# A recurrent kernel's start reordered: block 0 in two unequal transfers, the first gating weight on two queues, new orders on VectorE and ScalarE

**Profiler page.** One profiled execution on the slowest core, in us unless ns is written; L12 is line 12 of the kernel. 1 busy time (PEld: TensorE's weight loads), 2 busy tenths in 40 slices (PEclk: granted clock), 3 DMA queues, 4 the chain that ended last, 5 costly groups with the idle time before them and its releaser, 6 DMA issues. The chain is left out here.

```text
span 1156.0 us, 65953 instructions
## 1 busy us (share of the span) xinstructions
PE 1141.1 (99%) x29092; PEld 907.9 (79%) x29092; DVE 729.1 (63%) x2834; ACT 506.3 (44%) x1545; POOL 770.0 (67%) x637
## 2 busy tenths in 40 slices
PE   7999999999999999999999999999999999999998
PEld 4578888888888888888888888888888888888875
DVE  6766666666666666666666666666666666665543
ACT  2444444445444445444445444445444445444431
POOL 1687666777666777667777667777667777667731
PEclk8999999999999999999999999999999999999999
DMA  9412222222222222222222222222222222211111
GB/s 202 77 49 68 60 60 71 69 61 65 63 56 72 69 55 71 61 58 72 70 58 67 63 54 73 68 57 72 60 56 73 70 59 68 60 29 40 40 40 48
DMA packets 148909, 74.60 MB, mean 65 GB/s; under 512 B 15884, under 2 KB 147088, under 8 KB 148624
## 3 DMA queue, kind: packets, MB, share of 16 engines
q1 hardware_dynamic: 147672, 69.16, 24.8%
q10 hardware_dynamic: 952, 1.23, 0.4%
HBM read 36.77 MB, written 33.55 MB: 61 GB/s over the span
## 5 line engine op out<-in xcount | busy, mean ns | idle before, releaser
L886 PE MATMUL z<-wh_sb,h_t 128*32 128x128 f32 x16384 | 555.0, 273 | 2.2 <-DVE h_t L626 1.0
L886 PEld LDWEIGHTS z<-wh_sb,h_t 128*32 128x32 f32 x16384 | 494.3, 110 | 74.5 <-issue 9.3
L626 DVE STREAM_TRANSPOSE h_t<-h_r 128x64 f32<-128x64 f32 x1024 | 190.3, 224 | 406.8 <-ACT h_r L313 406.7
L313 ACT ACTIVATE h_r<-z 128x64 f32<-128x64 f32 x1024 | 173.6, 221 | 581.0 <-PE z L886 577.7
L404 POOL TENSOR_TENSOR x_lo<-x_s,x_hi 128x512 f16<-128x512 f32 x124 | 144.4, 1165 | 179.4 <-ACT x_s L330 179.4
L400 POOL TENSOR_TENSOR x_t<-yd,x_t 128x512 f32<-128x512 f32 x128 | 163.7, 1279 | 111.5 <-DVE yd L570 111.4
L810 PE MATMUL y_ps<-xs_hi,w_hi 128*32 128x512 f16 x2176 | 225.1, 379 | 0.0
L421 POOL TENSOR_TENSOR o_t<-h_t,x_t 128x512 f32<-128x512 f32 x127 | 161.7, 1285 | 76.4 <-DVE h_t L626 67.9
L810 PE MATMUL xw_ps<-x_hi,wx_hi 128*32 128x512 f16 x1984 | 211.5, 379 | 0.0
L810 PE MATMUL xw_ps<-x_hi,wx_lo 128*32 128x512 f16 x1984 | 211.5, 379 | 0.0
L810 PE MATMUL xw_ps<-x_lo,wx_hi 128*32 128x512 f16 x1984 | 211.5, 379 | 0.0
(11 more groups left out here) (87 smaller groups left out, 889.9 us busy)
## 6 DMA issues: line engine op xcount, KB each, us to landing
out_dram<-o_r SPq DMA_DIRECT2D x508, 64.0 KB, 1.8
x_in<-in_x_dram SPq DMA_DIRECT2D x448, 64.0 KB, 2.3
x_in<-in_x_dram SPq DMA_DIRECT2D x12, 256.0 KB, 6.9
x_in<-in_x_dram SPq DMA_DIRECT2D x8, 128.0 KB, 6.7
w_sb<-in_L_cond_weight_dram ACTq DMA_DIRECT2D x4, 256.0 KB, 6.6
wx_sb<-in_L_cond_Wx_dram SPq DMA_DIRECT2D x4, 256.0 KB, 7.4
wh_sb<-in_L_cond_Wh_dram SPq DMA_DIRECT2D x4, 256.0 KB, 6.4
out_dram<-o_r SPq DMA_DIRECT2D x3, 48.0 KB
```

The costliest lines, as they stand in the source:

```text
L313: nc.scalar.activation(h_r[:, t % 2, at:at + PW], z[t % 2][:, at:at + PW], ACT.Tanh).then_inc(h_done, 1)
L626: nc.vector.transpose(h_t[:, t, PC * part:PC * part + PC].rearrange("p c b -> p (c b)"), h_r[:, t % 2, PW * part:PW * part + PW]).then_inc ...
L886: mm = nc.tensor.matmul(z[t % 2][G * j:G * j + G, 0:128], h_t[:, (t - 1) % STEPS, k], wh_sb[:, k, 128 * j:128 * j + 128], start=False, sto ...
```

**Starting point.**

| | us |
|---|---|
| median of 3 runs | 1157.79 |
| the profiled execution's own time | 1157.98 |
| its span | 1156.0 |
| TensorE busy | 1141.1 (99%) |
| VectorE busy | 729.1 (63%) |
| ScalarE busy | 506.3 (44%) |
| GpSimd busy | 770.0 (67%) |

**Task.**

```python
ys  = cond * 512 ** -0.5
d   = rsqrt(einsum('bi,io->bo', ys * ys, W0 * W0) + 1e-8)
x1  = x + einsum('bsi,io->bso', x * ys[:, None, :], W0) * d[:, None, :]
xw  = x1 @ Wx + b
h_t = tanh(xw_t + h_(t-1) @ Wh)          # h_0 = cond, 512 steps
out = x1 + h
```

**Change tried.** Block 0 of x comes in two transfers of 4 and 12 steps (before: 8 and 8). Two quarters of W0 are issued on SyncE's queue between them, and two remain on ScalarE's queue. The warm-up matmuls read xs[:, 0] (float32, cleared by GpSimd) in place of a float16 tile. y of block 0 is computed for four steps, then for twelve. On VectorE the maxima of W0, the scaling of y, the maximum of block 1 and the scales of W0 are interleaved in another order, the scales of Wx come after the first seed, and the maximum of block 2 is taken by quarters, three of them in window 0, where the steps that follow from it come later. On ScalarE the biases of block 0 and the high halves of block 1 alternate differently. On TensorE the sum for the scale of block 1 comes after five parts of xw, all parts of xw come before the scale of Wx, six of the twelve passes of y_chunk(1, 0) come before that scale, and the other six are the first fill of window 0.

```diff
@@ -18,6 +18,8 @@
 QT = 4
 NQ = STEPS // QT
 HALF = STEPS // 2
+
+FIRST = [(0, QT), (QT, STEPS)]
 PARTS = 2
 PC = NC // PARTS
 PW = PC * G
@@ -90,7 +92,6 @@
         bias_t = sb("bias_t", [128, NC, G])
 
         ones = sb("ones", [128, G], BF16)
-        warm = sb("warm", [128, 512], F16)
         wtop_c = sb("wtop_c", [128, 3, G])
         wtop_r = sb("wtop_r", [128, 3, G])
         wtop = sb("wtop", [128, 3], BF16)
@@ -216,7 +217,7 @@
 
         def maxed(m):
 
-            return m if m <= 2 else 2 + HALF + STEPS * (m - 3)
+            return m if m <= 1 else 1 + NQ if m == 2 else 1 + NQ + HALF + STEPS * (m - 3)
 
         block = ctx.enter_context(nc.Block())
 
@@ -251,17 +252,21 @@
                     sp.dma_start(out_rows[j][:, start:start + QT, :],
                                  o_r[G * j:G * j + G, q]).then_inc(o_stored[q], DMA)
 
-            for half in range(2):
-                at = HALF * half
+            def load_first(i):
+                a, b = FIRST[i]
                 for j in range(NJ):
-                    sp.dma_start(x_in[G * j:G * j + G, 0, at:at + HALF],
-                                 x_rows[j][:, at:at + HALF, :]).then_inc(x_half[half], DMA)
+                    sp.dma_start(x_in[G * j:G * j + G, 0, a:b], x_rows[j][:, a:b, :]).then_inc(x_first[i], DMA)
+
+            load_first(0)
+            for j in range(NJ // 2):
+                sp.dma_start(w0_sb[G * j:G * j + G], weight_rows(w0)[j]).then_inc(w0_in, DMA)
+            load_first(1)
             sp.wait_ge(bias_clear, 1)
             sp.dma_start(bias_r[0:128:G, :], bias.rearrange("(j c) -> j c", j=NJ)).then_inc(bias_in, DMA)
 
-            sp.wait_ge(x_half[0], NJ * DMA)
+            sp.wait_ge(w0_in, NJ * DMA)
             load(1)
-            sp.wait_ge(x_half[1], NJ * DMA)
+            sp.wait_ge(x_first[1], NJ * DMA)
             for j in range(NJ):
                 sp.dma_start(wx_sb[G * j:G * j + G], weight_rows(wx)[j]).then_inc(wx_in, DMA)
             sp.wait_ge(x_loaded[1], NJ * DMA)
@@ -291,7 +296,7 @@
         @block.scalar
         def _(act):
             act.dma_start(cond_r[:, :], cond_rows).then_inc(cond_in, DMA)
-            for j in range(NJ):
+            for j in range(NJ // 2, NJ):
                 act.dma_start(w0_sb[G * j:G * j + G], weight_rows(w0)[j]).then_inc(w0_in, DMA)
             act.wait_ge(probe_clear, 1)
             nc.scalar.activation(table_probe[:, 0:1], table_probe[:, 0:1], ACT.Sqrt).then_inc(probe_rooted, 1)
@@ -365,14 +370,14 @@
             for k in range(NC):
                 high_w(0, w0_sb, w0_hi, k, w0_hi_done)
             act.wait_ge(bias_done, 1)
+            add_bias(0, 0)
             xs_high(1, 0)
             xs_high(1, 1)
-            add_bias(0, 0)
             add_bias(0, 1)
+            add_bias(0, 2)
             xs_high(1, 2)
-            add_bias(0, 2)
+            add_bias(0, 3)
             xs_high(1, 3)
-            add_bias(0, 3)
             for k in range(2):
                 high_w(2, wx_sb, wx_hi, k, wx_hi_done)
                 scaled_wx(k)
@@ -387,7 +392,7 @@
 
         @block.gpsimd
         def _(pool):
-            nc.gpsimd.memset(warm[:, :], 0.0).then_inc(warm_clear, 1)
+            nc.gpsimd.memset(xs[:, 0], 0.0).then_inc(warm_clear, 1)
 
             def w_low(w_hi, w_lo, k, hi_done, lo_done):
                 pool.wait_ge(hi_done, 2 * k + 2)
@@ -472,8 +477,8 @@
         def _(dve):
             def turn_x(m, q):
                 if m == 0:
-                    if q % 2 == 0:
-                        dve.wait_ge(x_half[q // 2], NJ * DMA)
+                    if q < len(FIRST):
+                        dve.wait_ge(x_first[q], NJ * DMA)
                 elif q == 0:
                     wait_loaded(dve, m)
                     after(dve, x1_done, NC * (m - 1))
@@ -493,6 +498,13 @@
                     wait_loaded(dve, m)
                     dve.wait_ge(xtop_folded, m - 1)
                 nc.vector.tensor_reduce(xmax[:, t:t + 2], x_in[:, m % NX, t:t + 2, :], AXIS.X, ALU.max,
+                                        apply_absolute_value=True).then_inc(x_maxed, 1)
+
+            def max_quarter(m, q):
+                if q == 0:
+                    wait_loaded(dve, m)
+                    dve.wait_ge(xtop_folded, m - 1)
+                nc.vector.tensor_reduce(xmax[:, QT * q:QT * q + QT], x_in[:, m % NX, QT * q:QT * q + QT], AXIS.X, ALU.max,
                                         apply_absolute_value=True).then_inc(x_maxed, 1)
 
             def max_block(m):
@@ -637,22 +649,27 @@
                         turn_out(n, 2)
                     if live(nxt) and t in (11, 12, 13, 14):
                         turn_xwb(nxt, t - 11)
+
+                    if n == 0 and t < NQ - 1:
+                        max_quarter(2, t + 1)
                     if live(ahead):
-                        if t == 0:
+                        if n == 0 and t == 2:
+                            top_fold(ahead)
+                        if t == (3 if n == 0 else 0):
                             top_spread(ahead)
-                        if t == 1:
+                        if t == (4 if n == 0 else 1):
                             top_done(ahead)
-                        if t == 3:
+                        if t == (6 if n == 0 else 3):
                             top_hold(ahead)
-                        if t == 4:
+                        if t == (6 if n == 0 else 4):
                             top_power(ahead)
-                        if t == 5:
+                        if t == (7 if n == 0 else 5):
                             x1_up_of(ahead)
-                        if t == 6:
+                        if t == (7 if n == 0 else 6):
                             ys_scale(ahead)
-                        if t == 7:
+                        if t == (8 if n == 0 else 7):
                             dem_scale(ahead)
-                        if t == 8:
+                        if t == (9 if n == 0 else 8):
                             xw_down_of(ahead)
                     if live(far) and t == 15:
                         top_fold(far)
@@ -674,12 +691,11 @@
             dve.wait_ge(tops_clear, 3)
             nc.vector.tensor_reduce(wtop_c[:, 1, 0:1], ys_flat, AXIS.X, ALU.max, apply_absolute_value=True).then_inc(wtop_step, 1)
 
-            def scale_x0(half, c):
+            def scale_x0(i, c):
+                a, b = FIRST[i]
                 if c == 0:
-                    dve.wait_ge(x_turned, 2 * half + 2)
-                at = HALF * half
-                nc.vector.tensor_tensor(xs0[:, c, at:at + HALF], x_t[:, 0, c, at:at + HALF],
-                                        ys[:, c:c + 1, :].broadcast_to([128, HALF, B]),
+                    dve.wait_ge(x_turned, b // QT)
+                nc.vector.tensor_tensor(xs0[:, c, a:b], x_t[:, 0, c, a:b], ys[:, c:c + 1, :].broadcast_to([128, b - a, B]),
                                         ALU.mult).then_inc(xs0_done, 1)
 
             def top_w0(k):
@@ -727,19 +743,16 @@
                 nc.vector.tensor_tensor(out[:, :], a[:, :], b[:, :], ALU.mult).then_inc(dem_step, 1)
 
             turn_x(0, 0)
-            turn_x(0, 1)
             for c in range(NC):
                 scale_x0(0, c)
-            for k in range(NC):
-                top_w0(k)
+            top_w0(0)
+            for q in range(1, NQ):
+                turn_x(0, q)
+            for c in range(NC):
+                scale_x0(1, c)
             dve.wait_ge(dem_summed, 1)
             nc.vector.tensor_scalar(dem_s[:, :], sum_ps[:, 0:128], EPS, None, ALU.add).then_inc(dem_step, 1)
-            top_turn(0, 2, wtop_step, 1 + NC)
-            turn_x(0, 2)
-            top_groups(0, 2, wtop_step, 2 + NC)
-            turn_x(0, 3)
-            for c in range(NC):
-                scale_x0(1, c)
+            top_w0(1)
             dve.wait_ge(dem_root, 1)
             nc.vector.reciprocal(dem_0[:, :], dem_0[:, :]).then_inc(dem_step, 1)
             dem_mult(dem_q, dem_0, dem_0, 2)
@@ -749,53 +762,56 @@
             dem_mult(dem_q, dem_0, dem_q, 5)
             dve.wait_ge(dem_step, 6)
             nc.vector.transpose(dem[:, :, :].rearrange("p c b -> p (c b)"), dem_q[:, :]).then_inc(dem_step, 1)
+            top_w0(2)
+            dve.wait_ge(dem_step, 7)
+            scale_y(0, 0)
+            top_w0(3)
+            scale_y(0, 1)
+            top_turn(0, 2, wtop_step, 1 + NC)
+            top_groups(0, 2, wtop_step, 2 + NC)
+            scale_y(0, 2)
+            max_block(1)
             w_held(0, 2, wtop_step, 1)
+            top_fold(1)
             w_power(0, 2, wtop_step, 4 + NC)
+            scale_y(0, 3)
             w_up(0, 2, wtop_step, 5 + NC)
-            dve.wait_ge(dem_step, 7)
+            top_spread(1)
+            dve.wait_ge(w_up_done, 1)
+            nc.vector.tensor_scalar(ys_n[:, :, :].rearrange("p c b -> p (c b)"), ys_flat, wup[:, 1:2],
+                                    2.0 ** -(W_UP + 1), ALU.mult, ALU.mult).then_inc(ys_done, 1)
+            top_done(1)
```

(83 more changed lines are left out.)

**Outcome.** Run time went up by 0.74%.

The kernel after has a median of 1166.15 us in 4 runs (1165.23 to 1167.05) against 1157.79 us: a ratio of 1.0074, interval 1.0061 to 1.0086. It is slower by 8.4 us. The profiled execution took 1167.05 us, with a span of 1165.0 us, 9.0 more than before.

What follows compares the result with a forecast made beforehand. TensorE was taken to bound the kernel, 99% busy, with VectorE and ScalarE only keeping up. The terms 0.1 + 1.0 + 1.95 gave 3.1 us slower: 1160.9 us, range 1157.9 to 1163.2.

Steps and rivals of the forecast that it cites:

- W0 lands near 9 us, TensorE can't use it, and the start comes out even: Start: W0 near 9 us instead of 11.9, but float32 warm rounds hold TensorE to near 14 us; about the same.
- The first chain at 46.2 with six passes done, net nothing: Before window 0: first chain at 46.2 with six passes done, against 47.40 with twelve, which took 2.6 us; net nothing.
- VectorE's work from dem_s, the first step of forming d, to the first seed: VectorE before the first chain: some 24 us of work from dem_s (18.5) to the first seed, with 2 to 3 us of waits.
- ScalarE's splits of Wx hold the first tanh: 1.0 us: Window 0: four splits of Wx (0.71 each) precede the first tanh; about 1.0 us of TensorE idle after its fill.
- The six passes make the first and last bias wait: 0.6 and 1.35 us: Window 0: xw products shift one step, so first and last bias wait ahead of the tanh, about 0.6 and 1.35 us.

**Why the prediction was wrong.**

The main cause is the new order on the three engines around the first chain, and its dearest part is that six of the twelve float16 passes for block 1 moved from the wait before the first chain into window 0. With them put back alone the kernel took 1160.97 us, against 1166.15 with the whole change and 1157.79 before. (In that round of runs the kernel before was timed at 1157.46, so 3.5 of the 8.4 us are left and 4.9 given back.) The direction was right; of a forecast of 3.1 us slower, 8.4 came.

**W0 lands near 9 us, TensorE can't use it, and the start comes out even.** W0 was there at 10.6, later than the estimate of 9, and the 96 float32 warm matmuls ended near 14.5, where 14 was foreseen (by the row that it used, 96 of 128 instructions of 14.3 us are 10.7 us at full clock and not 10.5). About right: with W0 on one queue again and float16 warm rounds, and all else as changed, the kernel took 1165.01 us, so about 1 us lies here by the timed runs, within the noise.

**The first chain at 46.2 with six passes done, net nothing.** This is the step that failed first. The chain started at 49.43: 2.03 us later than before and with 1.29 us of passes fewer behind it, so 3.3 us were lost. The term that was too small is VectorE's work from dem_s, the first step of forming d, to the first seed: put at some 24 us, it measured 26.9 us busy. With dem_s at 19.07, where 18.5 was put, and 2.7 us of waits, as foreseen, the seed came at 49.08. Two rows grew by 3.0 us between them. The four low halves of W0 took 4.79 us before and 6.76 after; the scaling ys_n took 0.28 and 1.34. After, both run beside GpSimd; before, ys_n ran with GpSimd idle, and of the low halves the last did so, and the first had begun ahead of GpSimd (0.74 and 0.75 us, the two between 1.78 and 1.76): the bias transpose used to come behind the low halves, ScalarE's high halves of x waited for it, and GpSimd waited for those. The change moved the transpose ahead, and let GpSimd loose on the same stretch. With GpSimd made to wait until the low halves are done, and nothing else changed, these took 4.84 us and the kernel 1163.09. No run moved ys_n away from GpSimd, so its cause is read from the trace alone. The Trainium skill (SBUF — State Buffer, "Who interferes with whom") says that a VectorE instruction with two SBUF inputs contends with a GpSimd instruction that reads SBUF. The trace agrees: one low half takes 0.74 us alone and 1.65 to 1.80 beside GpSimd, whose own subtraction goes from 1.16 to 1.62 us.

**What an idle TensorE costs afterwards: missing from the sum.** The prediction gave TensorE a wait and priced it as a wait. In truth it did 0.19 us of work from 45.4 to 49.4, and its granted clock over the next 4.3 us was 0.50: the first chain took 1.93 us instead of 1.06, and six passes 2.56 instead of 1.29. From the first chain to the first pass behind the second it was 5.68 us against 3.17, 2.5 us lost. The Trainium skill (TensorE: Matmul & The Clock Gate, "Part 1: The HAM clock gate") puts it that "the default state is throttled, and activity releases the throttle"; the trace agrees, with 0.50 after the wait and 1.00 later. With TensorE kept busy by unread passes the clock held at 1.00, and 1.30 us of this stretch came back in the trace; the timed runs, 1165.37 us, are too close to 1166.15 to show it.

**ScalarE's splits of Wx hold the first tanh: 1.0 us.** The mechanism was right and the price nearly so, but it lay hidden behind the slow clock: the tanh started at 52.31, right behind the last split, and TensorE's slow passes lasted to 53.7. Where the clock held, the wait showed as 1.13 us. So this and the clock can't be added; taking one away uncovers the other.

**The six passes make the first and last bias wait: 0.6 and 1.35 us.** Right: the waits in the records are 0.71 and 1.36 us, and with the biases of window 0 one step later these two waits were gone and the kernel took 1163.35 us (2.9 us given back against the kernel before timed beside it, 2.0 of them in window 0 by the trace). A third wait of 0.44 us, and small tails, were not foreseen; together window 0 lost 3.2 us beside the six passes themselves, and with the six passes put back it lost none of them.

So the measured 9.06 us up to window 1 are 2.03 (later first chain), 2.5 (slow clock), 1.3 (passes that used to fill the wait) and 3.2 (waits in window 0). The prediction held the last (as 1.95) and 1.0 for the tanh; the first three terms it set to nearly nothing. With the passes put back, the trace splits what is left up to window 1 (3.4 us): 2.2 in the late first chain (49.57 against 47.40) and 1.2 between it and the first pass behind the second (4.38 us against 3.17), where the tanh waits for the splits of Wx. What stays open is how much of that would go with the scale of Wx back ahead of the first seed: moving it back by itself was not tried. With the passes, GpSimd's order, W0's queue and the warm rounds all put back, 2.7 us were still left.

**What to carry to other kernels.**

Work that is moved out of the way must land where something fills the place it left: the six passes were what TensorE had to do while VectorE finished, and in the next window every fixed step of another engine was then set against the wrong pass. When an order is changed, check what an engine used to be held back from as well as what it now waits for: a released engine can slow down the very instruction that ends the path. And gains found one by one don't add up where the next wait stands close behind: three edits worth 4.9, 2.7 and about 0.8 us by themselves (the passes put back, GpSimd held back, W0's queue and the warm rounds of before) gave 5.7 together, each reckoned against the kernel before timed beside it.

**What the runs showed of the hardware.**

The clock fell behind short waits too: with GpSimd held back, TensorE waited 0.54 us, did a sum of 0.19 us, waited 1.26 us more, and its next chain took 1.94 us where 1.06 is full speed. With the passes put back, waits of 0.97, 0.29 and 0.88 us with passes between them left the clock at 1.00. Passes between the waits were no warrant: with the passes, GpSimd's order, W0's queue and the warm rounds all put back, TensorE waited 0.17, 1.63 and 0.28 us with passes between, and the first chain took 1.92 us, at a granted clock of 0.50 from 48.4 to 51.4 us.

A VectorE instruction with one tensor as input can be caught by GpSimd too. ys_n, 0.28 us before, started at 31.60 beside a GpSimd sum that ran from 31.57 to 32.86, and ended at 32.94. The Trainium skill (SBUF — State Buffer, "Who interferes with whom") says of a VectorE instruction in a mode that uses two ports, which a tensor_scalar can enter, that whoever issues first holds the shared ports for the whole instruction and the other blocks; the trace agrees, 1.34 us being the sum's 1.29 and little more, though no profile shows the mode. The scaling dem_b bears it out: 0.24 us before, with GpSimd idle; 0.55 after, where it ended at 44.57 and GpSimd's subtraction at 44.49; and 0.78 with GpSimd held back, where it ended at 41.38 and GpSimd's at 41.29.
